# Starting one of two interleaved streams eight cycles late and letting it catch up, with a re-cut input stage, in a fused attention and graph kernel

## The chip, the cores and the metric

One NeuronCore of a Trainium2 chip runs the whole program. The metric is the device time of one execution in microseconds; lower is better.

## The reference, cut to what matters

x is 4096x128, adj is 4096x4096, all in float32.

```python
h = relu(layernorm(x))                                    # 4096x128
S = (h @ W_l) @ (h @ W_r).T                               # 4096x4096 scores
O = softmax(S) @ h @ W_h @ W_g
x = x + adj @ h + gamma * O                               # first pass over adj
h = relu(layernorm(x))
scale = sum(d_list * filt * d_list, axis=0)
x = x + adj @ (scale[:, None] * (adj @ (h @ weight))) + bias   # second and third use of adj
```

## The kernel before, in words

Every large product is made of three matmuls over values split into a high and a low half (`stat_hi`/`stat_lo` for h, `keyT_hi`/`keyT_lo` for the keys, `a_hi`/`a_lo` for adj, `pT_hi`/`pT_lo` for the probabilities): hi·hi, hi·lo and lo·hi.

The order of the work is written out by hand, once for each engine, as a loop over cycles n. The first 128 cycles (ONE = 128) are the first pass; 16 of them are one block of 512 rows (c = n // 16, and `at` = n % 16 counts within the block). After them comes the second pass over adj. All engines run the same cycles, tied by semaphores; each engine takes its instructions strictly in the order of its own loop, and an instruction that waits holds all behind it.

What happens in cycle n of the first pass:

- **Scores.** TensorE makes score piece n (`score_unit`, 6 matmuls, L874) in the PSUM pair `sco_ps`; VectorE moves it to SBUF with its row minimum (`score_move`, L437), which frees `sco_ps` for piece n+1. ScalarE takes the exponential (`exp_piece`, L692).
- **Probabilities**, eight and nine cycles behind the scores. TensorE transposes piece n-8 into `pT_ps` (`prob_turn`, 8 transposes, L885). ScalarE copies the high half (`prob_high`, L683), VectorE makes the low half (`prob_low`, L461), and TensorE uses them in cycle n+1 (`prob_use`, 6 matmuls, L898 to L900).
- **adj.** Unit n is a 128x1024 piece of adj. VectorE transposes it in 32x32 blocks in its cycle n-2 (`turn`, L457, TURN_AHEAD = 2), into one of three buffers `turned`. SyncE stores it back to HBM for the second pass (`keep`, L214). ScalarE makes the high half in its cycle n-1 (`high`, L679), GpSimd the low half (`low`, L326), and TensorE multiplies in cycle n (`unit`, 6 matmuls, L913 to L915). `a_hi` and `a_lo` have two buffers each, so `high` of unit n waits until unit n-2 has been multiplied.

Two loops matter for the change. ScalarE's, in each cycle, in this order (`high` is for the next cycle, the probabilities for eight cycles before):

```python
if 0 <= n + 1 < ONE:
    high(n + 1)          # waits: unit n-1 multiplied
...
prob_high(n - TR_LAG)    # waits: its transposes done
...
exp_piece(row // 4, row % 4, 1 - n % 2)
```

And TensorE's: `score_unit(n)`, `prob_use(n - 9)`, `prob_turn(n - 8)`, `unit(n)`. VectorE's order is `score_move(n)`, `turn(n + 2)`, the small work of the block, `prob_low(n - 8)`. The small work is spread over `at`: softmax coefficients at 1 and 2 (`coef_second`), the attention rows added at 3 and 10 (`att_add`, L500), the second layernorm at 11 and 12 (`norm_first`, `norm_second`, L516). TensorE has its own extras: `turn_rows` at 0, `att_rows` (L931) at 2 and 9, `queries` at 6, `norm_turn` at 13, `times_weight` at 14.

Ahead of the cycles lies a set-up: x comes in as two halves, VectorE takes statistics (L374) and moments, ScalarE the square root (L642); the first 8 tiles are normalised on VectorE (L412, L415), the next 8 on ScalarE (`x_norm`, L647). TensorE transposes h (`h_turn`, L839), ScalarE and VectorE split it into `keys` (`key_high` L656, `key_low` L391), and the first queries are made (L845 to L847). The second half of x goes through the same steps inside cycles 0 to 7, and score piece 8 waits for the last keys. The low half `stat_lo` of h is made on VectorE (L422 in the set-up, L595 in cycle 7).

## Time and profile before

| | |
|---|---|
| median of 3 runs | 1132.6 us (1127.48 to 1132.68) |
| profiled execution, its own time | 1134.83 us |
| its span, first to last instruction | 1133.0 us |
| TensorE matmul busy | 1061.4 us, 94% |
| VectorE, ScalarE, GpSimd busy | 75%, 63%, 29% |
| granted TensorE clock, mean | 0.989 of full |

The span is 1.8 us shorter than the execution's own time; the profiled execution is 2.2 us above the median of the runs. A line such as `L874` is the line of the kernel; "idle before" is the time for which the engine had nothing running ahead of the instruction, and the arrow names what released it.

### The profile page before, as it was taken

To read this page: it belongs to the slowest core of one execution; us is meant where nothing else is said; L and a number is where in the kernel's file an instruction comes from. 1 tells how busy PE (TensorE), PEld (TensorE's weight loads), DVE (VectorE), ACT (ScalarE), POOL (GpSimd) and SP (SyncE) were. 2 spreads that over 40 slices of the span, in tenths; PEclk is the share of its full clock that TensorE was granted. 3 is DMA by queue.
4 is the path that set the end of the run, shared out by engine and by line. 5 is a ranking of instruction groups with operands and counts; after the bars stand their busy time and mean duration, and the time that the engine had idled before them with its cause. 6 is when DMAs were issued, how large, how long until landed. Compare 5 with 4: busy or idle time off the path is not lost.

```text
span 1133.0 us, 14523 instructions
## 1 busy us (share of the span) xinstructions
PE 1061.4 (94%) x5248; PEld 875.4 (77%) x5248; DVE 849.1 (75%) x1203; ACT 716.1 (63%) x905; POOL 323.9 (29%) x147
## 2 busy tenths in 40 slices
PE   3679999999999999999999999988999999999968
PEld 2468887887887887887887887766888888888756
DVE  4867878878878878778778778558886666688856
ACT  3666666566666666666666656547885555577745
POOL 1454444444444445444444444101000000000000
PEclk9989999999999999999999999999999999999989
DMA  9858877877877887886886797449998676699961
GB/s 206 233 163 217 211 198 202 207 211 197 214 211 194 218 221 183 216 225 182 209 229 186 200 236 263 166 162 427 430 384 313 251 286 245 229 367 405 377 252 38
DMA packets 120663, 270.93 MB, mean 239 GB/s; under 512 B 7952, under 2 KB 94736, under 8 KB 113168
## 3 DMA queue, kind: packets, MB, share of 16 engines
q1 hardware_dynamic: 113952, 267.41, 76.5%
q10 hardware_dynamic: 6640, 2.59, 1.0%
q8 instruction: 42, 0.69, 0.3%
q14 instruction: 29, 0.24, 0.1%
HBM read 195.00 MB, written 74.97 MB: 238 GB/s over the span
## 4 chain that ended last, share of the span: by engine, by line
PE 81%; DVE 10%; issue 3%; DMA 2%; ACT 2%; POOL 1%; ACTq 1%; SPq 0%; DVEq 0%; POOLq 0%
PE bank L874 13%; PE bank L885 9%; PE bank L898 5%; PE bank L980 5%; PE bank L982 5%; PE bank L981 5%; PE bank L900 5%; PE bank L899 5%; PE bank L985 5%; PE bank L987 4%; PE bank L913 4%; PE bank L986 4%; PE bank L915 4%; PE bank L914 4%; DVE probT L461 2%
## 5 line engine op out<-in xcount | busy, mean ns | idle before, releaser
L326 POOL TENSOR_TENSOR asplit<-turned,asplit 128x1024 fp32r<-128x1024 f32 x128 | 307.1, 2399 | 373.3 <-ACT asplit L679 373.3
L683 ACT ACTIVATE probT<-bank 128x1024 fp32r<-128x1024 f32 x128 | 131.5, 1027 | 252.7 <-PE bank L885 252.7
L437 DVE TENSOR_SCALAR_CACHE_REDUCE slots<-bank 128x1024 f32<-128x1024 f32 x128 | 156.5, 1222 | 85.8 <-PE bank L874 85.8
L461 DVE TENSOR_TENSOR probT<-bank,probT 128x1024 fp32r<-128x1024 f32 x128 | 156.3, 1221 | 78.6 <-ACT probT L683 77.2
L874 PE MATMUL bank<-keys,qsplit 128*128 128x512 f32 x768 | 202.3, 399 | 5.8 <-DVE keys L391 2.5
L874 PEld LDWEIGHTS bank<-keys,qsplit 128*128 128x128 f32 x768 | 143.3, 190 | 37.6 <-DVE slots L437 3.2
L457 DVE STREAM_TRANSPOSE turned<-adj_raw 128x1024 f32<-128x1024 f32 x128 | 158.9, 1242 | 0.3 <-issue 0.3
L692 ACT ACTIVATE slots<-slots,small 128x1024 f32<-128x1024 f32 x128 | 146.3, 1143 | 1.6 <-DVE small L444 1.5
L679 ACT ACTIVATE asplit<-turned 128x1024 fp32r<-128x1024 f32 x128 | 134.2, 1049 | 9.2 <-DVE turned L457 4.7
L885 PEld LDWEIGHTS bank<-ident,slots 128*128 128x128 f32 x1024 | 120.3, 141 | 17.1 <-issue 0.2
L885 PE MATMUL bank<-ident,slots 128*128 128x128 f32 x1024 | 133.4, 273 | 0.0
L913 PE MATMUL bank<-asplit,stat_hi 128*128 128x512 f32 x256 | 112.1, 438 | 10.9 <-POOL asplit L326 10.9
L898 PE MATMUL bank<-probT,stat_hi 128*128 128x512 f32 x256 | 104.2, 407 | 16.9 <-DVE probT L461 16.8
L915 PE MATMUL bank<-asplit,stat_lo 128*128 128x512 f32 x256 | 101.6, 397 | 0.0
L914 PE MATMUL bank<-asplit,stat_hi 128*128 128x512 f32 x256 | 101.1, 395 | 0.0
L542 DVE TENSOR_TENSOR asplit<-slots,asplit 128x1024 fp32r<-128x1024 f32 x66 | 79.7, 1223 | 28.5 <-ACT asplit L742 25.4
L900 PE MATMUL bank<-probT,stat_lo 128*128 128x512 f32 x256 | 100.6, 393 | 0.0
L899 PE MATMUL bank<-probT,stat_hi 128*128 128x512 f32 x256 | 100.1, 391 | 0.0
L742 ACT ACTIVATE asplit<-slots 128x1024 fp32r<-128x1024 f32 x66 | 69.4, 1060 | 26.2 <-PE bank L987 19.1
L898 PEld LDWEIGHTS bank<-probT,stat_hi 128*128 128x128 f32 x256 | 47.9, 187 | 40.3 <-DVE probT L461 30.7
L542 DVE TENSOR_TENSOR asplit<-adj_raw,asplit 128x1024 fp32r<-128x1024 f32 x48 | 58.1, 1222 | 18.6 <-ACT asplit L742 17.0
L742 ACT ACTIVATE asplit<-adj_raw 128x1024 fp32r<-128x1024 f32 x48 | 50.4, 1059 | 29.1 <-PE bank L987 12.9
(153 smaller groups left out, 1784.1 us busy)
## 6 DMA issues: line engine op xcount, KB each, us to landing
slots<-adjT SPq DMA_DIRECT2D x33, 2048.0 KB, 10.1
adj_raw<-in_adj_dram SPq DMA_DIRECT2D x128, 512.0 KB, 8.4
adjT<-turned SPq DMA_DIRECT2D x128, 512.0 KB, 4.7
adj_raw<-adjT SPq DMA_DIRECT2D x23, 2048.0 KB, 9.9
xw_dram<-xw_new SPq DMA_DIRECT2D x14, 256.0 KB, 8.1
slots<-in_x_dram SPq DMA_DIRECT2D x8, 256.0 KB, 8.1
xb<-in_x_dram SPq DMA_DIRECT2D x32, 64.0 KB, 2.6
x_dram<-xb SPq DMA_DIRECT2D x8, 256.0 KB, 5.3
```

What stands on the lines that cost most here:

```text
L326: nc.gpsimd.tensor_tensor(a_lo[n % 2], turned[n % NT], a_hi[n % 2].bitcast(f32), ALU.subtract)\
L437: nc.vector.tensor_scalar(slot[slot_of[b][j][i]], sco_ps[:, :], -1.0, None, ALU.mult, ALU.min, accum_out=pmin[:, v:v + 1]).then_inc(sco_ou ...
L457: nc.vector.transpose(dst, src).then_inc(adj_turned, 1)
L461: nc.vector.tensor_tensor(pT_lo, pT_ps[:, :], pT_hi.bitcast(f32), ALU.subtract).then_inc(pT_lo_ok, 1)
L874: last = mm(sco_ps[:, 512 * f:512 * (f + 1)], a, k[:, col:col + 512], start=s, stop=e)
L885: last = tr(pT_ps[:, 512 * k + P * j:512 * k + P * (j + 1)], slot[slot_of[b][j][i]][:, col:col + P], ident[:, :])
L898: mm(pv_ps, stat_hi[:, t, :], hi, start=v == 0 and k == 0, stop=False)
L899: mm(pv_ps, stat_hi[:, t, :], lo, start=False, stop=False)
L900: last = mm(pv_ps, stat_lo[:, t, :], hi, start=False, stop=v == GB - 1 and k == 1)
L913: mm(acc_ps, stat_hi[:, t, :], hi, start=n % UNITS == 0 and k == 0, stop=False)
L914: mm(acc_ps, stat_hi[:, t, :], lo, start=False, stop=False)
L915: last = mm(acc_ps, stat_lo[:, t, :], hi, start=False, stop=n % UNITS == UNITS - 1 and k == 1)
```

## The change

Three things are changed together.

1. The adj stream of the first pass starts in cycle 8 instead of 0. The list `first_cycle` says in which cycle a unit is multiplied: unit n in cycle n + 8 - n // 15. Every 15 units the lag shrinks by one, so eight cycles hold two units: cycles 22, 36, 50, 64, 78, 92, 106 and 120 (units 14 and 15, 29 and 30, ..., 119 and 120). Unit 127 is again in cycle 127. `turn`, `keep`, `high`, `low` and `unit` all follow this list, with the same distances as before. The rows of a block are taken out of PSUM, transposed and added (`acc_take`, `turn_rows`, `rows_add`) when the block's last unit is done, now behind the first attention half.
2. The set-up takes x as two quarters and a half. The first 16 tiles are all normalised on ScalarE; of the second half, 12 tiles on ScalarE, 4 at a time in cycles 2 to 4, and 4 on VectorE in cycle 2. Steps on the keys 4 to 7 follow one in each cycle. The table of the square root is asked for ahead of time. The 21 late small loads move from ScalarE's queue to SyncE's, ahead of the first load of adj.
3. `stat_lo` is made on GpSimd: two parts ahead of the late loads' work, two ahead of the first `low`.

The diff, cut to its core:

```diff
     TR_LAG, PV_LAG = 8, 9
-    TURN_AHEAD, HI_AHEAD = 2, 1
+    TURN_AHEAD = 2
+    FIRST_LAG = 8
...
+        first_cycle = [n + FIRST_LAG - n // (ONE // FIRST_LAG - 1) for n in range(ONE)]
+
+        def first_units(n):
+            return [u for u in range(ONE) if first_cycle[u] == n]
+
+
+        first_done = {first_cycle[UNITS * c + UNITS - 1] + 1: c for c in range(BLOCKS)}
+
+        add_cycle = {max(n + 1, UNITS * (c + 1) + 4): c for n, c in first_done.items()}
...
+            for g in range(2):
+                for q in range(NQ):
+                    sp.dma_start(xs[SQ * q:SQ * (q + 1), 8 * g:8 * g + 8, :], xq[0, q][:, 8 * g:8 * g + 8])\
+                      .then_inc(x_in[g], 16)
             for q in range(NQ):
-                sp.dma_start(xs[SQ * q:SQ * (q + 1), 0:HT, :], xq[0, q]).then_inc(x_in[0], 16)
+                sp.dma_start(xs[SQ * q:SQ * (q + 1), HT:TILES, :], xq[1, q]).then_inc(x_in[2], 16)
+            for t, w in ((wh_sb, w_h), (wg_sb, w_g), (w1_sb[:, :], weight)):
+                sp.dma_start(t, w[:, :]).then_inc(late_in, 16)
+            sp.dma_start(gamma_sb[:, :], gamma[None, :].to_broadcast([P, 1])).then_inc(late_in, 16)
+            sp.dma_start(bias_sb[:, :], bias[None, :].to_broadcast([P, D])).then_inc(late_in, 16)
+            for t, w in ((dl, d_list), (fl, filt)):
+                for h in range(2):
+                    for q in range(NQ):
+                        sp.dma_start(t[HT * h:HT * (h + 1), :, SQ * q:SQ * (q + 1)],
+                                     w.rearrange("j (h q b s) -> h q b j s", h=2, q=NQ, s=SQ)[h, q]).then_inc(late_in, 16)
             load(0, range(NQ))
-            for q in range(NQ):
-                sp.dma_start(xs[SQ * q:SQ * (q + 1), HT:TILES, :], xq[1, q]).then_inc(x_in[1], 16)
             load(1, range(NQ))
             for n in range(-TURN_AHEAD, ONE + 16):
-                u = n + TURN_AHEAD
-                if u < ONE:
+                for u in first_units(n + TURN_AHEAD):
...
+            def stat_low(g):
+                pool.wait_ge(stat_hi_ok, g + 1)
+                ts = slice(8 * g, 8 * g + 8)
+                nc.gpsimd.tensor_tensor(stat_lo[:, ts, :], xs[:, ts, :], stat_hi[:, ts, :].bitcast(f32), ALU.subtract)\
+                  .then_inc(stat_lo_ok, 1)
+
+            for g in range(2):
+                stat_low(g)
...
             nc.gpsimd.tensor_tensor(srow, srow, fl[:, 2, :], ALU.add).then_inc(srow_ok, 1)
+            for g in range(2, 4):
+                stat_low(g)
             for n in range(-1, ONE + 16):
-                if n + 1 < ONE:
-                    low(n + 1)
+                for u in first_units(n + 1):
+                    low(u)
...
             dve.wait_ge(x_in[0], 16 * NQ)
-            x_stats(0, 0, HT)
-            x_moments(0)
+            x_stats(0, 8)
+            x_moments(0, 8)
             dve.wait_ge(pe_setup, 2)
             link(nc.vector.tensor_copy(g_hi[:, :], misc[1][:, 0:D]))
             nc.vector.tensor_tensor(g_lo[:, :], misc[1][:, 0:D], g_hi[:, :].bitcast(f32), ALU.subtract)\
               .then_inc(products_ok, 1)
-            x_rstd(0)
-            for t in range(HT // 2):
-                nc.vector.tensor_scalar(xs[:, t, :], xs[:, t, :], xmom[:, 2, t:t + 1], xmom[:, 1, t:t + 1],
-                                        ALU.subtract, ALU.mult).then_inc(norm_ok, 1)
-            dve.wait_ge(norm_ok, HT // 2)
-            nc.vector.tensor_scalar(xs[:, 0:HT // 2, :], xs[:, 0:HT // 2, :], 0.0, None, ALU.max).then_inc(relu_ok, 1)
-            for g in range(4):
+            x_rstd(0, 0, 8)
+            dve.wait_ge(x_in[1], 16 * NQ)
+            x_stats(8, HT)
+            x_moments(8, HT)
+            key_low(0)
+            x_rstd(1, 8, HT)
+            for g in (1, 2, 3):
                 key_low(g)
             query_low(0)
-            for g in range(2):
-                dve.wait_ge(stat_hi_ok, g + 1)
-                ts = slice(8 * g, 8 * g + 8)
-                nc.vector.tensor_tensor(stat_lo[:, ts, :], xs[:, ts, :], stat_hi[:, ts, :].bitcast(f32), ALU.subtract)\
-                  .then_inc(stat_lo_ok, 1)
 
...
             def rows_add(c):
                 dve.wait_ge(rows_raw, c + 1)
-                dve.wait_ge(xb_in[c % 2], 16 * NQ * (c // 2 + 1))
+                dve.wait_ge(att_ok, 2 * c + 1)
                 r = xb_all[:, c % 2]
                 nc.vector.tensor_tensor(r, misc[0].rearrange("p (j d) -> p j d", j=CT), r, ALU.add).then_inc(rows_ok, 1)
 
             def att_add(c, g):
                 dve.wait_ge(att_raw, 2 * c + g + 1)
                 if g == 0:
+                    dve.wait_ge(xb_in[c % 2], 16 * NQ * (c // 2 + 1))
+                else:
                     dve.wait_ge(rows_ok, c + 1)
-                else:
-                    dve.wait_ge(att_ok, 2 * c + 1)
...
-                if 0 <= n + TURN_AHEAD < ONE:
-                    turn(n + TURN_AHEAD)
+                for u in first_units(n + TURN_AHEAD):
+                    turn(u)
 
                 if n == 0:
-                    dve.wait_ge(x_in[1], 16 * NQ)
-                    x_stats(1, HT, HT + HT // 2)
+                    dve.wait_ge(x_in[2], 16 * NQ)
+                    x_stats(HT, HT + HT // 2)
                 if n == 1:
-                    x_stats(1, HT + HT // 2, TILES)
+                    x_stats(HT + HT // 2, TILES)
+                    x_moments(HT, TILES)
                 if n == 2:
-                    x_moments(1)
+                    x_rstd(2, HT, TILES)
+                    for t in range(TILES - 4, TILES):
+                        nc.vector.tensor_scalar(xs[:, t, :], xs[:, t, :], xmom[:, 2, t:t + 1], xmom[:, 1, t:t + 1],
+                                                ALU.subtract, ALU.mult).then_inc(norm_ok, 1)
+                    dve.wait_ge(norm_ok, 4)
+                    nc.vector.tensor_scalar(xs[:, TILES - 4:TILES, :], xs[:, TILES - 4:TILES, :], 0.0, None, ALU.max)\
+                      .then_inc(relu_ok, 1)
                 if n == 3:
-                    x_rstd(1)
...
-                if n == 6:
-                    key_low(4)
-                    key_low(5)
-                if n == 7:
-                    key_low(6)
-                    key_low(7)
-                    for g in (2, 3):
-                        dve.wait_ge(stat_hi_ok, g + 1)
-                        ts = slice(8 * g, 8 * g + 8)
-                        nc.vector.tensor_tensor(stat_lo[:, ts, :], xs[:, ts, :], stat_hi[:, ts, :].bitcast(f32),
-                                                ALU.subtract).then_inc(stat_lo_ok, 1)
+                if 4 <= n < 8:
+                    key_low(n)
...
                         if at == 1:
-                            rows_add(c)
                             coef_first(c)
                         if at == 2:
                             coef_second(c)
                         if at == 3:
                             att_add(c, 0)
+                        if n in add_cycle:
+                            rows_add(add_cycle[n])
...
             for t, w in ((wl_sb, w_l), (wr_sb, w_r)):
                 act.dma_start(t, w[:, :]).then_inc(wlr_in, 16)
-            for t, w in ((wh_sb, w_h), (wg_sb, w_g), (w1_sb[:, :], weight)):
-                act.dma_start(t, w[:, :]).then_inc(late_in, 16)
-            act.dma_start(gamma_sb[:, :], gamma[None, :].to_broadcast([P, 1])).then_inc(late_in, 16)
-            act.dma_start(bias_sb[:, :], bias[None, :].to_broadcast([P, D])).then_inc(late_in, 16)
...
             act.wait_ge(ident_ok, 2)
-            x_std(0)
+
+            nc.scalar.activation(small[:, 138:139], eps_sb[:, 0:1], ACT.Sqrt, bias=eps_sb[:, 0:1])
+            act.wait_ge(xvar_ok, 1)
+            x_std(0, 8)
             act.wait_ge(rstd_ok, 1)
-            x_norm(HT // 2, HT)
-            for g in range(4):
-                key_high(g)
-            act.wait_ge(relu_ok, 1)
+            x_norm(0, 8)
+            act.wait_ge(xvar_ok, 2)
+            x_std(8, HT)
+            key_high(0)
+            key_high(1)
+            act.wait_ge(rstd_ok, 2)
+            x_norm(8, HT)
+            act.wait_ge(h_act, 8)
             stat_high(0)
+            key_high(2)
+            key_high(3)
             query_high(0)
-            act.wait_ge(h_act, HT // 2)
+            act.wait_ge(h_act, HT)
             stat_high(1)
...
             for n in range(-1, CYCLES + 4):
-                if n >= 16 and n % 16 == 0 and n <= ONE:
-                    acc_take(n // 16 - 1)
-                if 0 <= n + 1 < ONE:
-                    high(n + 1)
+                if n in first_done:
+                    acc_take(first_done[n])
+                for u in first_units(n + 1):
+                    high(u)
+                if n == 2:
+                    act.wait_ge(rstd_ok, 3)
+                    x_norm(HT, HT + 4)
                 if n == 3:
-                    act.wait_ge(rstd_ok, 2)
-                    x_norm(HT, HT + HT // 2)
+                    x_norm(HT + 4, HT + 8)
+                    key_high(4)
                 if n == 4:
-                    x_norm(HT + HT // 2, TILES)
+                    x_norm(HT + 8, HT + 12)
+                    key_high(5)
                 if n == 5:
-                    act.wait_ge(h_act, HT // 2 + HT)
+                    act.wait_ge(h_act, HT + 8)
                     stat_high(2)
+                    key_high(6)
+                if n == 6:
+                    act.wait_ge(h_act, HT + 12)
+                    act.wait_ge(relu_ok, 1)
                     stat_high(3)
-                if n == 6:
-                    key_high(4)
-                    key_high(5)
-                if n == 7:
-                    key_high(6)
                     key_high(7)
...
-                if n == 2:
-                    x_std(1)
+                if n == 1:
+                    act.wait_ge(xvar_ok, 3)
+                    x_std(HT, TILES)
...
             for g in range(4):
-                if g < 2:
-                    pe.wait_ge(relu_ok, 1)
-                else:
-                    pe.wait_ge(h_act, HT // 2)
+                pe.wait_ge(h_act, 4 * g + 4)
                 h_turn(g)
             pe.wait_ge(products_ok, 2)
...
-                if 0 <= c < BLOCKS and at == 0:
-                    pe.wait_ge(acc_out, c + 1)
-                    wait(pe, xw_lo_ok, c)
+                if n in first_done:
+                    pe.wait_ge(acc_out, first_done[n] + 1)
+                    wait(pe, xw_lo_ok, first_done[n])
                     turn_rows(0)
                 y = n - ONE
                 if y - 1 in done_at:
                     rows2(done_at[y - 1][0])
-                if n < ONE:
-                    unit(n)
-                elif y < TWO:
+                for u in first_units(n):
+                    unit(u)
+                if 0 <= y < TWO:
                     unit2(y)
                 if n == 2:
                     pe.wait_ge(late_in, 16 * LATE_LOADS)
@@ -1027,16 +1051,14 @@
                 if n == 4:
                     pe.wait_ge(products_ok, 3)
                     mm(misc[0][:, 2 * D:3 * D], wT[:, 2, :], wg_sb, start=True, stop=True).then_inc(pe_setup, 1)
-                if n == 5:
-                    pe.wait_ge(h_act, HT // 2 + HT)
-                    for g in (4, 5):
-                        pe.wait_ge(keyT_done, g - 3)
-                        h_turn(g)
-                if n == 6:
-                    pe.wait_ge(keyT_done, 3)
-                    h_turn(6)
-                    pe.wait_ge(products_ok, 4)
-                    h_turn(7)
+                if 2 <= n < 6:
+                    g = n + 2
+                    if g < 7:
+                        pe.wait_ge(h_act, 4 * g + 4)
+                    else:
+                        pe.wait_ge(relu_ok, 1)
+                    pe.wait_ge(keyT_done, g - 3)
+                    h_turn(g)
                 if n < ONE and at == 6 and c + 2 < BLOCKS:
                     if c < 0:
                         pe.wait_ge(q_split, 1)
```

## Rows read from the trace of the kernel before

**Rows 1.** Page, part 1: busy us (share of the span) xinstructions.

```profile
PE 1061.4 (94%) x5248; PEld 875.4 (77%) x5248; DVE 849.1 (75%) x1203; ACT 716.1 (63%) x905; POOL 323.9 (29%) x147
```

**Rows 2.** Windows: stretch, length, busy of PE, PEld, DVE, ACT, POOL, clock, DMA.

```profile
26.00:73.00 47.00, 32.21 (x119) 24.18 (x119) 32.32 (x64) 33.55 (x52) 21.36 (x9) 0.89 0.81 211
73.00:85.00 12.00, 10.41 (x44) 8.17 (x45) 11.23 (x12) 4.06 (x6) 5.75 (x2) 0.86 0.51 147
85.00:720.00 635.00, 625.64 (x3314) 522.50 (x3312) 497.80 (x781) 408.79 (x545) 288.75 (x124) 1.00 0.79 211
```

**Rows 3.** Waits between 85 and 720 us: us in total, times, longest.

```profile
PEld bank L898 <- DVE probT L461: 18.4, 28, 1.6
```

**Rows 4.** Timeline of TensorE, cycles 10 and 11: start us, us, what.

```profile
85.55 1.53 PE L874 MATMUL bank<-keys,qsplit 128*128 128x512 f32 x6
...
90.56 1.54 PE L874 MATMUL bank<-keys,qsplit 128*128 128x512 f32 x6
91.94 0.39 PE L898 MATMUL bank<-probT,stat_hi 128*128 128x512 f32 x1
...
95.33 0.39 PE L915 MATMUL bank<-asplit,stat_lo 128*128 128x512 f32 x1
```

**Rows 5.** Timeline of ScalarE in cycle 11.

```profile
94.38 1.03 ACT L683 ACTIVATE probT<-bank 128x1024 fp32r<-128x1024 f32 x1 [1.91 <-PE bank L885]
95.31 1.14 ACT L692 ACTIVATE slots<-slots,small 128x1024 f32<-128x1024 f32 x1
...
96.43 1.05 ACT L679 ACTIVATE asplit<-turned 128x1024 fp32r<-128x1024 f32 x1
```

**Rows 6.** Timeline of VectorE, cycles 11 and 12.

```profile
95.44 1.23 DVE L461 TENSOR_TENSOR probT<-bank,probT 128x1024 fp32r<-128x1024 f32 x1 [0.68 <-ACT probT L683]
97.11 1.23 DVE L437 TENSOR_SCALAR_CACHE_REDUCE slots<-bank 128x1024 f32<-128x1024 f32 x1 [0.45 <-PE bank L874]
...
98.26 1.24 DVE L457 STREAM_TRANSPOSE turned<-adj_raw 128x1024 f32<-128x1024 f32 x1
100.42 1.22 DVE L461 TENSOR_TENSOR probT<-bank,probT 128x1024 fp32r<-128x1024 f32 x1 [0.92 <-ACT probT L683]
```

**Rows 7.** Timeline, 33 to 38 us: unit 0's last matmul, `high` of unit 2.

```profile
35.77 0.63 PE L915 MATMUL bank<-asplit,stat_lo 128*128 128x512 f32 x1
...
36.50 1.06 ACT L679 ACTIVATE asplit<-turned 128x1024 fp32r<-128x1024 f32 x1 [4.38 <-PE bank L915]
```

**Rows 8.** Groups of VectorE, 85 to 720 us: count, busy us, mean ns, idle before.

```profile
L500 DVE SCALAR_TENSOR_TENSOR xb<-bank,small,xb 128x128 f32<-128x128 f32 x56 | 15.2, 333 | 0.0
L516 DVE TENSOR_SCALAR hn<-xb,small 128x128 f32<-128x128 f32 x28 | 15.0, 593 | 0.3
```

**Rows 9.** Timeline of VectorE in the set-up.

```profile
8.83 3.19 DVE L374 BATCH_NORM_STATS2 uT<-slots 128x6 f32<-128x128 f32 x16 [2.08 <-DMA slots<-in_x_dram]
...
22.67 0.69 DVE L391 TENSOR_TENSOR keys<-bank,keys 128x512 fp32r<-128x512 f32 x1 [0.16 <-ACT keys L656]
```

**Rows 10.** Timeline of ScalarE in the set-up.

```profile
13.39 1.28 ACT L642 ACT_TABLE_LOAD   x1 [13.39 <-DVE uT L369]
...
15.53 3.19 ACT L647 ACTIVATE slots<-slots,uT 128x128 f32<-128x128 f32 x8 [0.53 <-DVE uT L385]
```

**Rows 11.** Timeline of TensorE, 26 to 80 us.

```profile
26.54 2.93 PE L874 MATMUL bank<-keys,qsplit 128*128 128x512 f32 x6 [1.41 <-DVE qsplit L397]
...
58.65 0.80 PE L913 MATMUL bank<-asplit,stat_hi 128*128 128x512 f32 x1 [5.92 <-POOL asplit L326]
...
73.35 2.09 PE L874 MATMUL bank<-keys,qsplit 128*128 128x512 f32 x6 [2.53 <-DVE keys L391]
```

**Rows 12.** Timeline, 15 to 50 us: the same small VectorE operation alone, and beside GpSimd.

```profile
15.32 0.17 DVE L385 SCALAR_TENSOR_TENSOR uT<-uT 128x16 f32<-128x16 f32 x1
...
47.02 2.38 POOL L326 TENSOR_TENSOR asplit<-turned,asplit 128x1024 fp32r<-128x1024 f32 x1 [2.77 <-ACT asplit L679]
...
48.35 1.08 DVE L385 SCALAR_TENSOR_TENSOR uT<-uT 128x16 f32<-128x16 f32 x1
```

35 lines of the change are left out of this document (14 added, 21 removed).

## The prediction

> **What bounds the kernel now.** I read the busy shares first, then the windows, then the waits, then one cycle engine by engine. TensorE is busy for 94% of the span [rows 1]. The windows show where it is not: from 26 to 73 us, cycles 0 to 7, it works 32.2 of 47.0 us, part of it at the half clock; from 73 to 85 us, cycles 8 and 9, 10.4 of 12.0; from 85 to 720 us 625.6 of 635.0 [rows 2]. So the first pass has two parts: a start in which the engines wait for each other, and 118 cycles in which TensorE is the bound. In that second part the longest wait is the load of the first weights of `prob_use` for `prob_low`, 28 times, 18.4 us in all [rows 3].
>
> The reader should see how tight that chain is. A plain cycle takes 90.56 - 85.55 = 5.01 us, and six matmuls take 91.94 - 90.56 = 1.38 us of it [rows 4]. Count cycle 11 from its start at 90.56. The transposes end, and `prob_high` starts at +3.82 (94.38) [rows 5]; `prob_low` follows at +4.88 and ends at +6.11 (95.44 + 1.23) [rows 6]; `prob_use` of the next cycle is due at 5.01 + 1.38 = +6.39, its weights a little before. Between the transposes and that use, TensorE has only one unit of adj and one score piece to do, 2.76 us, against some 2.4 us of ScalarE and VectorE. There are 0.1 to 0.2 us to spare: whatever delays `prob_high` reaches TensorE nearly whole.
>
> **The start.** Set-up: the first quarter of x is half the bytes of the first half, which landed at 8.83 us [rows 9]; I put the quarter at 6.0 us, an estimate, between 5 and 7.5. From there statistics of 8 tiles 1.6 (half of 3.19), moments 1.4 (12.02 to 13.39), root and reciprocal 0.9 without the table load of 1.28, which now lies ahead, 8 normalisations on ScalarE 3.2, root, two `key_high`, one `key_low` and the second reciprocal 2.2, 8 more normalisations 3.2 [rows 9, 10]. Then `stat_high`, as large as a `high`, 1.05 [rows 5], two `key_high` 1.2, `key_low` 0.7, and 3.2 us for the queries, as before (23.36 to 26.54) [rows 9, 11]. The sum is 18.6, so score 0 starts near 24.6 instead of 26.5. The 16 normalisations in a row on ScalarE eat most of what the early quarter gives. The 21 late loads and the later load of adj on SyncE cost nothing: adj is first wanted in cycle 6, and the late loads in cycle 2; if they came last of all they would hold TensorE in cycle 2.
>
> Cycles 0 to 7 then have no adj on any engine. The floor of a cycle is score, then move, in turn: 1.54 + 1.23 and the hand-overs, 3.0 us, or 2.93 + 1.23, 4.3 us, at the half clock [rows 4, 6, 11]. Eight are 24 to 34 us. On top, each `h_turn` of the second half waits on TensorE in front of the next score, for normalisations that stand on ScalarE behind a root, two table loads and exponentials: about 3 us in cycle 2, and up to 1.5 in 3 and 4. The last key is ready after the move and a transpose of cycle 7. Followed step by step this gives cycle 8 at 58 us with the full clock throughout and at 64 with the half clock; I take 61 (73.35 before [rows 11]). Cycles 8 and 9 took 12.2 us (73.35 to 85.55), with VectorE busy for 11.2 of 12.0 [rows 2], two parts of `stat_lo` among that, which GpSimd now makes beside cycles 5 and 6; I take 11.8, 12.2 still being possible. Cycle 10 starts near 73, not 85.55: **12.5 us gained**, between 9.5 and 17.5.
>
> `stat_lo` on GpSimd has a side to it. A small VectorE operation with two SBUF inputs took 0.17 us alone and 1.08 us beside a `low`, ending when that ended [rows 12]. The sum does not move, because in cycles 5 and 6, where these parts fall, VectorE reads one input from PSUM or has only one; unhidden it would be up to 2.4 us once. The Trainium skill ("SBUF — State Buffer", "Who interferes with whom") states that VectorE and GpSimd share a pair of ports that is locked for a whole instruction when VectorE has two SBUF inputs; by that rule, the trace agrees.
>
> **The catch-up.** Eight cycles d hold two units, a and b. Count from the start of cycle d-1 in the steady state, with nothing else in it.
>
> 1. ScalarE's loop has `high(a)` and `high(b)` in cycle d-1, ahead of `prob_high`. `a_hi` has two buffers, so `high(b)` waits for unit a-1, which TensorE multiplies at the end of this very cycle d-1, after the transposes. Its last matmul ends at +5.16 (95.33 + 0.39 = 95.72) [rows 4]. That such a wait is real shows in the start: `high` of unit 2 sat idle 4.38 us and began 0.1 us after unit 0 had ended [rows 7].
> 2. `high(b)` runs 5.26 to 6.31, `prob_high` 6.31 to 7.34 instead of 3.82 to 4.85, `prob_low` 7.37 to 8.60 [rows 5, 6]. `prob_use` of cycle d starts at 8.65 instead of 6.39: **2.3 us** of stall.
> 3. From the start of `prob_use` to the end of a unit's last matmul are 3.78 us (91.94 to 95.72) [rows 4]. Unit a is done at 12.43. ScalarE's next `high`, for unit b+1, waits for just that, and holds the next `prob_high`: `high` to 13.6, `prob_high` to 14.6, `prob_low` to 15.9. TensorE in the meantime does unit b and the score of d+1 and is at `prob_use` at 15.0: **0.9 us**.
> 4. The six matmuls of unit b themselves, 1.38 us. They were in cycles 0 to 7 before; all of them come back here, on the path.
>
> That is 4.6 us for each pair and 36.6 for eight. GpSimd keeps up: it has `high(a)` early and needs 2.4 us for each [rows 12].
>
> Then VectorE: in cycle d-2 it has two `turn`. In an even cycle, as all eight are, it sat idle 0.92 us ahead of `prob_low` [rows 6]; 1.24 more makes `prob_low` 0.3 late. Where the cycle has block work too (34 with `coef_second`, 76 with `norm_second`, 4 x 0.59, 90 with `att_add`, 4 x 0.33 [rows 8]) the whole 1.2 counts. In 62 the weight matmuls cover it. Sum 3 x 1.2 + 4 x 0.3 = 4.8; bounds 0 and 10. Against it: TensorE's extras behind the units in five of the cycles concerned (`norm_turn`, `att_rows` twice, `times_weight`, `queries`) cover 0.5 to 0.9 each (eight transposes take 5.01 - 3 x 1.38 = 0.9, four half of it), less about 1.2 for ScalarE's own extras in two. And VectorE already makes TensorE wait, 18.4 us or 2.3 a block [rows 3], most of it behind the second layernorm at 11 and 12; cycles 92 and 93 fall there, and I let the new stalls take in 1.6 of it. Together -4. Moving `acc_take`, `turn_rows` and `rows_add` changes neither counts nor the path; their cover is the same cycle of TensorE, and a single one uncovered would cost 0.6 us. **37 us lost**, between 29 and 43. The hand-over to the second pass, from cycle 120, is as before but for its place in time.
>
> **Sum.** 1134.8 (the profiled execution's own time) - 12.5 + 37 = 1159.3. That execution lies 2.2 us above the median of the runs, so against the median it is 1157; I say 1158.
>
> **Rivals.**
>
> - *Clock lost at each stall.* TensorE fell to half of its clock after a wait of 2.53 us: six matmuls took 2.09 us where 1.54 is usual, and the window has a mean clock of 0.86 [rows 2, 4, 11]. The stalls of 2.3 us are nearly as long, though in dense work. A drop costs the time of the matmuls done at the low level, some 1.5 us; eight give 12: 1170. The Trainium skill ("TensorE: Matmul & The Clock Gate", "What's actually happening") states that the gate follows how busy the engine has lately been and halves the clock after idleness. By that rule, the trace agrees.
> - *The start gives nothing*, since the holds on `h_turn` take up what the missing units free. ScalarE has 33.6 of 47 us busy there [rows 2], which speaks for some of it. 1135 + 37 = 1172.
> - *The catch-up waits are covered.* If `prob_high` were not held (say unit a-1 ends before ScalarE comes to `high(b)`), only the matmuls would count: 11 us lost against 12.5 gained, 1133. Against it stand the order of the loops and rows 7.
> - *Faster: the start comes to its floor.* Cycle 8 at 24.6 + 24 = 49 us, cycle 10 at 60, 25 us gained. It decides only if a pair costs less than 25 / 8 = 3.1 us; with the waits half covered, 2.2 us a pair, 1135 - 25 + 18 = 1128, and with the matmuls alone 1121. For it: the units of adj are gone from all engines, and VectorE had 32.3 us of work in the 47 with them [rows 2]. Against it: the holds of `h_turn`.
>
> **How the numbers follow.** Main case 0.72; clock lost 0.08; start gives nothing 0.06; waits covered 0.08; floor of the start with cheap pairs 0.06. The main case's bounds are 9.5 to 17.5 gained and 29 to 43 lost, which leaves 1146 to 1168 on its own time at the ends that are likely together. The range 1143 to 1169 leaves out the two last cases and most of the second and third above it. A difference of 0.5% is 5.7 us and about what can be told. Slower by more than that: 0.86; within it 0.08; faster 0.06.
>
> **What would show it.** In the profile after: score 0 at 24 to 26 us; no adj matmul before cycle 8, which starts at 58 to 64; cycles of 6.4 us plus 2.3 us at 22, 36, 50 and so on, with the first weight load of `prob_use` waiting for `prob_low` about 2.3 us there and 0.9 in the next; eight new waits of some 3 us of the `high` line for the unit's last matmul; the wait total of rows 3 up by about 25 us. If ScalarE's `high` shows no waits for the adj matmuls, the prediction is wrong; if cycle 10 starts under 65 us, its gain is mis-sized.

## The result and the profile after

The kernel after the change takes **1152.9 us** (median of 5 runs, 1144.97 to 1155.66) against 1127.5 for the kernel before on the same chip: a ratio of **1.0216, interval 1.0167 to 1.0266**. It is slower, by 25 us. The forecast was 1158 with a range of 1143 to 1169.

The profiled execution of the kernel after is the lowest of its five, 1144.97 us with a span of 1143.1. Its shares, in the form of [rows 1]:

```profile
PE 1067.1 (93%) x5248; PEld 873.7 (76%) x5248; DVE 844.1 (74%) x1203; ACT 717.6 (63%) x911; POOL 332.3 (29%) x151
```

The counts say that the change moves work and hardly adds any; POOL has its four parts of `stat_lo`. The windows of the same execution, in the columns of [rows 2]: cycles 0 to 7, cycles 8 and 9, and from cycle 10 on.

```profile
26.00:57.00 31.00, 19.26 (x67) 12.74 (x65) 21.18 (x58) 21.45 (x38) 10.11 (x8) 0.94 0.49 101
57.00:66.00 9.00, 8.52 (x44) 6.95 (x45) 7.12 (x10) 4.75 (x6) 4.99 (x3) 1.00 0.41 146
66.00:738.00 672.00, 644.47 (x3361) 532.71 (x3359) 508.79 (x789) 415.86 (x551) 307.59 (x132) 0.99 0.79 212
```

The clock of 0.94 in the first row reads too high for these cycles: score pieces 0 to 3 take 2.9 us each, which is the half clock, and pieces 4 to 7 take 1.6. The start has lost 16 us and more; the stretch behind it has grown from 635 to 672 us for the same pieces of scores, and TensorE's busy time there only from 625.6 to 644.5, of which 11 are the eight units of six matmuls that were done earlier before. The start of a score piece is a clock for the whole kernel, since each cycle has one:

| score piece starts, us | before | after | difference |
|---|---|---|---|
| 0 | 26.54 | 23.75 | -2.8 |
| 8 | 73.35 | 57.48 | -15.9 |
| 10 | 85.55 | 66.48 | **-19.1** |
| 127 | 714.0 | 732.5 | +18.4 |
| end of the execution | 1134.8 | 1145.0 | +10.2 |

So 19.1 us are gained in the start, **37.5 lost** between pieces 10 and 127 (628.5 to 666.0 us), and 8.3 are gained again behind piece 127, where the change does nothing. Of that last term 5.8 us come from one place of the second pass, here in the trace of before and then of after (TensorE's timeline: start us, us, what, idle before it):

```profile
1096.42 0.79 PE L985 MATMUL bank<-probT,stat_hi 128*128 128x512 f32 x1 [9.08 <-DVE probT L542]
```

```profile
1107.58 0.79 PE L1009 MATMUL bank<-probT,stat_hi 128*128 128x512 f32 x1 [3.28 <-DVE probT L569]
```

VectorE was held behind a store of the output, by 10.27 us before and 4.50 after. The medians of the two kernels differ by 25 us and not by the 10 of these two executions, because the profiled one of before lies 7 us above the median beside which after was timed, and the one of after 8 us below its own. This wait differs from execution to execution; the repeat of the kernel after shows below what else does.

**The catch-up.** The waits between 66 and 738 us, in the columns of [rows 3]:

```profile
ACT asplit L702 <- PE bank L939: 63.0, 16, 5.8
...
PEld bank L922 <- DVE probT L488: 43.0, 42, 2.9
PE bank L922 <- DVE probT L488: 26.9, 27, 2.5
```

The first line is new: `high` waits for a unit's last matmul 16 times, two for each of the eight pairs. The second is the line of [rows 3], 18.4 us there, so +24.6. One pair shows the mechanism. TensorE around cycle 22, the first with two units:

```profile
127.53 0.39 PE L939 MATMUL bank<-asplit,stat_lo 128*128 128x512 f32 x1
127.76 1.52 PE L898 MATMUL bank<-keys,qsplit 128*128 128x512 f32 x6
...
131.30 0.50 PE L922 MATMUL bank<-probT,stat_hi 128*128 128x512 f32 x1 [2.02 <-DVE probT L488]
...
134.82 0.39 PE L939 MATMUL bank<-asplit,stat_lo 128*128 128x512 f32 x1
135.05 0.40 PE L937 MATMUL bank<-asplit,stat_hi 128*128 128x512 f32 x1
...
136.20 0.39 PE L939 MATMUL bank<-asplit,stat_lo 128*128 128x512 f32 x1
```

ScalarE in the same stretch:

```profile
128.02 1.06 ACT L702 ACTIVATE asplit<-turned 128x1024 fp32r<-128x1024 f32 x1 [3.34 <-PE bank L939]
128.98 1.00 ACT L706 ACTIVATE probT<-bank 128x1024 fp32r<-128x1024 f32 x1
...
135.31 1.06 ACT L702 ACTIVATE asplit<-turned 128x1024 fp32r<-128x1024 f32 x1 [4.20 <-PE bank L939]
136.27 1.01 ACT L706 ACTIVATE probT<-bank 128x1024 fp32r<-128x1024 f32 x1
```

And VectorE:

```profile
130.02 1.23 DVE L488 TENSOR_TENSOR probT<-bank,probT 128x1024 fp32r<-128x1024 f32 x1 [3.00 <-ACT probT L706]
...
137.32 1.22 DVE L488 TENSOR_TENSOR probT<-bank,probT 128x1024 fp32r<-128x1024 f32 x1 [3.78 <-ACT probT L706]
```

Read it in order. The unit before the pair ends at 127.53 + 0.39 = 127.92. The second `high` starts 0.1 us later, after 3.34 us of idle time, and the copy of the probabilities, whose input had long been ready, stands behind it until 128.98. The low half ends at 131.25, and the matmuls that use it start at 131.30 after 2.02 us. Then the same once more: unit a ends at 135.21, `high` starts at 135.31, `prob_high` at 136.27.

### The profile page after: what moved, and what is told of

Same layout as the page of the kernel before. It is cut to its first block, busy times and chain, and to the rows that moved or that the text cites. A ratio compares the mean times of both kernels' runs of the same rounds, so it can differ in the third digit from the quotient of the medians.

```text
span 1143.1 us, 14540 instructions
## 1 busy us (share of the span) xinstructions
PE 1067.1 (93%) x5248; PEld 873.7 (76%) x5248; DVE 844.1 (74%) x1203; ACT 717.6 (63%) x911; POOL 332.3 (29%) x151
## 4 chain that ended last, share of the span: by engine, by line
PE 80%; DVE 11%; ACT 5%; issue 2%; DMA 2%; ACTq 0%; POOL 0%; DVEq 0%
PE bank L898 12%; PE bank L909 9%; PE bank L922 6%; PE bank L1004 5%; PE bank L924 5%; PE bank L1009 5%; PE bank L923 5%; PE bank L1006 5%; PE bank L1005 5%; PE bank L1011 5%; PE bank L1010 5%; PE bank L939 4%; PE bank L937 4%; PE bank L938 4%; DVE probT L488 3%
## 5 line engine op out<-in xcount | busy, mean ns | idle before, releaser
L898 PE MATMUL bank<-keys,qsplit 128*128 128x512 f32 x768 | 204.7, 403 | 8.8 <-DVE slots L464 4.2
L715 ACT ACTIVATE slots<-slots,small 128x1024 f32<-128x1024 f32 x128 | 146.3, 1143 | 8.7 <-DVE small L471 8.6
L922 PE MATMUL bank<-probT,stat_hi 128*128 128x512 f32 x256 | 106.2, 415 | 34.6 <-DVE probT L488 34.6
L923 PE MATMUL bank<-probT,stat_hi 128*128 128x512 f32 x256 | 100.8, 394 | 0.0
L765 ACT ACTIVATE asplit<-adj_raw 128x1024 fp32r<-128x1024 f32 x48 | 50.4, 1059 | 21.9 <-PE bank L1011 12.8
```

The lines of the kernel that those rows point to most:

```text
L715: nc.scalar.activation(s, s, ACT.Exp, bias=nmax[:, c % 2, g, j:j + 1], scale=-1.0, accum_out=rpart[:, c % 2, e:e + 1]).then_inc(exp_ok, 1)
L898: last = mm(sco_ps[:, 512 * f:512 * (f + 1)], a, k[:, col:col + 512], start=s, stop=e)
L922: mm(pv_ps, stat_hi[:, t, :], hi, start=v == 0 and k == 0, stop=False)
L923: mm(pv_ps, stat_hi[:, t, :], lo, start=False, stop=False)
```

## The experiments

e1, e3, e4 and e7 stand against 29 runs of the kernel before on their chip (median 1124.0 us), the other four against 17 on theirs (1123.7); e2, e5 and e6 are single executions. Cycle starts are from the profiled execution of each, and gains and losses in them are against the one profiled execution of the kernel before. That one took 1134.8 us, 11 more than these medians, so the terms below don't add up to the ratios.

**e1_high_behind: the same change with ScalarE's loop in another order.** All work and every wait are kept; where a pair comes next, `high(b)` goes behind `prob_high`, and so does the next unit's `high` in the pair's own cycle.

```diff
+            def high_order(n):
+                us = first_units(n + 1)
+                if n >= TR_LAG and len(us) == 2:
+                    return us[:1], us[1:]
+                if n >= TR_LAG and len(first_units(n)) == 2:
+                    return [], us
+                return us, []
...
-                for u in first_units(n + 1):
+                ahead, behind = high_order(n)
+                for u in ahead:
                     high(u)
...
                     prob_high(n - TR_LAG)
+                for u in behind:
+                    high(u)
```

> The changed kernel with one thing moved on ScalarE: in the cycle ahead of a pair the `high` of the pair's second unit stands behind `prob_high`, and in the pair's own cycle the next unit's `high` does too. Main theory (ScalarE held at `high` delays the probabilities): the stalls go, of 2.3 and 0.9 us for a pair, 21 us in all as the changed kernel's trace has them, and with them the two drops of the clock in the first pass, 3 us. The pairs keep their eight times 1.38 us of matmuls. From cycle 10 to cycle 127 TensorE needs 13 to 15 us more than the kernel before, not 37.5; cycle 22 lasts 7.0 us, not 9.35; ratio to the kernel before 0.995 to 1.003. Rival A (the double transposes on VectorE and the extra matmuls are the bulk): cycle 22 stays above 9 us and the ratio above 1.015. Rival B (the wait only moves, to the low half on GpSimd ahead of the second unit): TensorE waits for GpSimd at the adj matmuls in cycles 22, 36, ... by 1 to 2 us each, ratio 1.007 to 1.015.

Measured: 1125.1 us, ratio 0.9979 (0.9945 to 1.0013). Score piece 10 starts at 68.7 us and 127 at 709.2: the catch-up costs **12.0 us** instead of 37.5, and a little less than the 13 to 15 expected. ScalarE around the same pair, then TensorE:

```profile
128.74 1.03 ACT L706 ACTIVATE probT<-bank 128x1024 fp32r<-128x1024 f32 x1 [1.88 <-PE bank L920]
...
130.19 1.06 ACT L702 ACTIVATE asplit<-turned 128x1024 fp32r<-128x1024 f32 x1 [0.42 <-PE bank L950]
```

```profile
129.93 1.54 PE L909 MATMUL bank<-keys,qsplit 128*128 128x512 f32 x6
131.31 0.39 PE L933 MATMUL bank<-probT,stat_hi 128*128 128x512 f32 x1
...
136.96 1.52 PE L909 MATMUL bank<-keys,qsplit 128*128 128x512 f32 x6
```

`prob_low` doesn't hold its use any more, which follows at 131.31 with no wait in front, and the cycle with both units takes 136.96 - 129.93 = 7.03 us, which is a plain one and 1.36. The waits between 68 and 710 us:

```profile
PEld bank L933 <- DVE probT L488: 19.8, 30, 1.3
...
ACT asplit L702 <- PE bank L950: 6.6, 16, 0.4
```

ScalarE's new wait has gone from 63.0 to 6.6 us, and TensorE's wait for `prob_low` from 43.0 to 19.8, where [rows 3] has 18.4. Nothing else was changed, so the place of `high` in the order is the whole of the loss but for the matmuls, 8 times 1.38 us, and 1.0 us in cycle 91. The 25.5 us that it cost hold the two falls of the clock behind its stalls, about 3 us. Piece 127 now starts 4.9 us earlier than in the profiled execution of before, but the timed runs show no gain over the kernel before.

**e2_b_only: one of the two moves.** Only `high(b)` goes behind `prob_high`; the next unit's `high` stays ahead of it. The edit, against e1:

```diff
                 if n >= TR_LAG and len(us) == 2:
                     return us[:1], us[1:]
-                if n >= TR_LAG and len(first_units(n)) == 2:
-                    return [], us
```

> Only the first half of the reordering: ScalarE's `high` of the pair's second unit goes behind `prob_high`, the `high` after the pair stays ahead of it. Main theory (two separate waits, each for its own unit): the 2.3 us in the pair's cycle are gone, the 0.9 us in the next cycle stay where nothing on TensorE covers them (37, 65, 107, 121): cycle 121 lasts 6.0 us as in the changed kernel, cycle 120 6.4; in all 4 to 6 us more than with both moved. Rival (one wait, which the first half cures): cycle 121 at 5.1 us.

Measured, one run: 1121.5 us. Cycle 22 costs 1.39 us more than before, as in e1; the 2.02 us stall is gone. But cycles 37, 65, 107 and 121 each take 0.91 to 0.95 us more than before, which e1 doesn't show, and cycles 8 to 127 together 5.8 us more than in e1 (the rest is mostly 0.9 in cycle 93 and 0.6 in 78). The line of ScalarE's wait stands between the 63.0 us of after and the 6.6 of e1:

```profile
ACT asplit L702 <- PE bank L948: 26.2, 16, 3.7
```

The two waits are separate, of two prices: about 2.3 and 0.94 us. That this execution as a whole is nevertheless 6.1 us shorter than the profiled one of e1 comes from behind piece 127, where it took 11.1 us less. (The 6.0 us expected for cycle 121 had left out that this cycle already takes 5.80 before; it took 6.75.)

**e3_lag_only: the late start alone**, with the set-up of the kernel before: x by halves, tiles 0 to 7 normalised on VectorE, `stat_lo` on VectorE, the late loads on ScalarE's queue. Two places of the edit, against the kernel after:

```diff
-x_in = [sem(f"x_in{i}") for i in range(3)]
+x_in = [sem(f"x_in{i}") for i in range(2)]
...
-            x_stats(0, 8)
-            x_moments(0, 8)
+            x_stats(0, 0, HT)
```

> The lag and its catch-up alone on the old set-up (x by halves, 8 tiles on VectorE, `stat_lo` on VectorE, late loads on ScalarE's queue). Main theory (the lag alone costs what its pairs cost, 37 us, and gives back only the units' share of the start): cycle 10 starts at 69 to 77 us, cycles 10 to 127 take 37 us more than before; ratio 1.020 to 1.027, a little above the changed kernel. Rival (the old set-up has no use for the room, since the holds on the transposes of h are the same): cycle 10 at 80 us or later, ratio over 1.027.

Measured: 1156.3 us, ratio 1.0276 (1.0231 to 1.0320). Score 0 starts at 26.7, 8 at 62.0, 10 at 74.2: the lag alone gives 11.3 us. Cycles 10 to 127 take 672.4 us, **43.9 more** than before: 6.9 more than expected, and 6.4 more than in the first profile of after. The lengths of the single cycles tell where the 6.4 come from: cycles 22, 50, 92 and 120 each take 1.6 us more than there. In these four the clock fell behind the wait, as it did in 36 and 64 in both executions. The repeat of the kernel after shows it best:

**e6_after_again: the kernel after, unchanged, once more.**

> The changed kernel unaltered, once more. In the run with the old set-up TensorE fell to the half clock behind six of the eight long stalls, in the changed kernel's profiled execution behind two, and each such pair took 1.5 us more. If the fall hangs on when the stall comes and not on the kernel, another execution has another number of them, between 0 and 8, and its stretch from cycle 10 to 127 is 34.5 us plus 1.5 us for each above the kernel before. If it is fixed by the kernel, there are two again and 37.5 us.

Measured, one run: 1158.3 us. Cycles 10 to 127 take **42.2 us** more than before, against 37.5 in the first profile. Windows around cycle 22 (columns of [rows 2]; the clock is the third from the end), then TensorE in them:

```profile
131.00:134.00 3.00, 0.98 (x4) 0.48 (x3) 1.61 (x2) 2.48 (x4) 2.35 (x1) 1.00 1.06 264
134.00:138.00 4.00, 4.00 (x17) 3.38 (x16) 1.91 (x3) 0.00 (x0) 0.00 (x0) 0.61 1.13 253
```

```profile
133.67 0.50 PE L922 MATMUL bank<-probT,stat_hi 128*128 128x512 f32 x1 [2.02 <-DVE probT L488]
...
135.39 1.91 PE L909 MATMUL bank<-ident,slots 128*128 128x128 f32 x8
...
136.95 0.77 PE L937 MATMUL bank<-asplit,stat_hi 128*128 128x512 f32 x1
```

The wait is the same 2.02 us as in the first profile of this kernel, but behind it the granted clock is 0.61 on average, and eight transposes take 1.91 us where they take 1.04 at full clock. Cycle 22 takes 1.6 us more than in the first profile. The clock fell like this behind five of the eight stalls here (22, 36, 50, 64, 92), behind two in the first profile (36, 64), behind six in e3 and behind four in e5 (36, 50, 64, 92). Every one of these falls stands behind a wait of TensorE of 2.0 to 2.5 us, of which each execution has six; the shorter ones, 1.55 us in 78 and 1.10 in 106, have none. In the other six profiled executions, e1 among them, TensorE has no wait of 2 us between pieces 10 and 127, and the clock never falls there. That is what was expected if the fall isn't fixed by the kernel: 34.5 us and 1.5 for each of five falls are 42.0. The start was hit as well: score piece 10 starts at 68.9 us instead of 66.5, with this window between:

```profile
56.00:63.00 7.00, 5.51 (x17) 4.64 (x18) 4.42 (x6) 2.79 (x4) 3.60 (x2) 0.53 0.20 77
```

So the kernel after gained 16.6 us at the start here and 19.1 in the first profile, and lost 42.2 and 37.5. (e1, e2 and e7, which start alike, gained 16.8, 17.5 and 17.0.) From this execution: 1134.8 - 16.6 + 42.2 - 2.1 (behind piece 127) = 1158.3. The first profile of the kernel after was a lucky one, with few falls of the clock and 4.50 us at the output store, where this one has 10.11.

**e4_setup_only: the new input stage and the new place of `stat_lo`, without the lag.**

```diff
-        first_cycle = [n + FIRST_LAG - n // (ONE // FIRST_LAG - 1) for n in range(ONE)]
+        first_cycle = list(range(ONE))
```

The first load of adj goes back ahead of the late loads, the last two parts of `stat_lo` behind `low` of cycle 6, and `h_turn(7)` to the bank that it had.

> The changed set-up without the lag: x by quarters, normalised on ScalarE, `stat_lo` on GpSimd, but unit n in cycle n as in the kernel before; the last two parts of `stat_lo` stand behind `low` of unit 7 on GpSimd, and adj's first load ahead of the late small loads. Main theory (most of the 19 us gained at the start come from the missing units, the set-up gives its 2.8 us at score 0 and some of the `stat_lo` time in cycle 8): cycle 10 starts at 77 to 83 us (85.5 before, 66.5 with the lag); ratio 0.993 to 0.998. Rival (the set-up carries the start): cycle 10 under 74 us, ratio under 0.99.

Measured: 1125.3 us, ratio 1.0000 (0.9969 to 1.0030). Score 0 starts at 23.5 us, but 8 at 73.0 (73.35 before) and 10 at 82.0. The three microseconds gained ahead of cycle 0 are gone by cycle 8, and one line of TensorE shows where:

```profile
49.95 1.11 PE L867 MATMUL bank<-ident,slots 128*128 128x128 f32 x4 [6.33 <-ACT slots L662]
```

`h_turn` waits 6.33 us for normalisations that stand on ScalarE behind `high`, exponentials and table loads. Piece 10 is 3.5 us early in this profile, 3.2 of them from cycles 8 and 9, and so inside the 77 to 83 expected; but the timed runs show nothing of it, and the ratio of 0.993 to 0.998 was missed. Within their interval of 0.3% either way the set-up alone is worth nothing. The lag alone gives 11.3 us, the two together 16.6 to 19.1: the lag is what takes ScalarE's other work out of the way of the normalisations.

**e5_stat_dve: the kernel after with `stat_lo` back on VectorE.**

```diff
-            for g in range(2):
-                stat_low(g)
...
-            for g in range(2, 4):
-                stat_low(g)
...
+            stat_low_dve(0)
+            stat_low_dve(1)
...
+                if n == 7:
+                    stat_low_dve(2)
+                    stat_low_dve(3)
```

> The changed kernel with `stat_lo` back on VectorE, two parts ahead of score piece 0's move and two in cycle 7. Main theory: the first two are hidden under score piece 0 (VectorE sat idle for 3.0 us there), the last two, 1.2 to 2.3 us each, delay the move of piece 8 and with it cycles 8 and 9; score 0 unchanged at 23.8 us, cycle 10 later by 1.5 to 4.5 us (66.5 in the changed kernel). Rival (GpSimd's part was no help, the port it shares cost as much): cycle 10 within 1 us of it.

Measured, one run: 1157.0 us; score 0 at 23.4, 8 at 57.4, 10 at 69.6. VectorE's own parts, first alone and then beside `low`:

```profile
23.22 2.35 DVE L450 TENSOR_TENSOR stat_lo<-slots,stat_hi 128x1024 fp32r<-128x1024 f32 x2
...
57.23 4.52 DVE L450 TENSOR_TENSOR stat_lo<-slots,stat_hi 128x1024 fp32r<-128x1024 f32 x2
```

The first two parts hide in the set-up. The last two take 4.52 us beside GpSimd instead of 2.35, and cycles 8 and 9 together take 12.2 us again, as before the change, against 9.0 in the first profile of after. Not all of these 3.2 us is the move, for the granted clock is 0.50 here from 59 to 62 us. The profile of e2, whose start is that of the kernel after, has the same 0.50 in the same window without the move, and its cycles 8 and 9 take 10.4 us. So about 1.4 us are the clock and **1.8 the move**. TensorE shows where they go, first here and then in e2:

```profile
63.55 1.66 PE L904 MATMUL bank<-keys,qsplit 128*128 128x512 f32 x6 [0.64 <-DVE slots L467]
65.81 0.50 PE L928 MATMUL bank<-probT,stat_hi 128*128 128x512 f32 x1 [0.61 <-DVE probT L491]
```

```profile
63.04 1.55 PE L907 MATMUL bank<-keys,qsplit 128*128 128x512 f32 x6
64.42 0.39 PE L931 MATMUL bank<-probT,stat_hi 128*128 128x512 f32 x1
```

The move of piece 8 and the next `prob_low` come late behind the two parts, and TensorE waits for each. The Trainium skill ("SBUF — State Buffer", "Who interferes with whom") calls the port pair of VectorE and GpSimd an exclusive lock; by that rule, the trace agrees: 2.35 us alone, 4.52 beside `low`.

**e7_at11: e1 with the pairs in a chosen cycle of the block.** The eight pairs fall in cycles 11, 27, 43 and so on, where TensorE waits for VectorE's second layernorm anyway.

```diff
-        first_cycle = [n + FIRST_LAG - n // (ONE // FIRST_LAG - 1) for n in range(ONE)]
+        first_cycle = []
+        for n in range(FIRST_LAG, ONE):
+            first_cycle += [n] * (2 if n % 16 == 11 else 1)
```

> As the run before (both `high` behind `prob_high`), and the eight pairs stand in cycles 11, 27, 43, ..., 123 in place of 22, 36, ..., 120: just ahead of the two cycles of each block in which TensorE waits for VectorE's second layernorm, 1.1 and 0.55 us in the kernel before. Main theory (the pair's remaining price is its matmuls alone, so they are cheapest where TensorE waits anyway): of 1.38 us a pair some 1.0 lies in the old wait; from cycle 10 to 127 TensorE needs 2 to 6 us more than the kernel before, ratio 0.984 to 0.992. Rival (VectorE is the bound around these cycles, and its second transpose, two cycles ahead, prolongs them as much): 12 us or more, ratio as in the run before or higher.

Measured: 1124.9 us, ratio 0.9977 (0.9942 to 1.0012); the catch-up costs 13.0 us, one more than in e1. Cycle 27 takes 1.35 us more than before and cycle 28 1.08 less, so the wait there is covered as I had hoped; but cycle 29 takes 1.19 more. VectorE in cycle 28, first in the kernel before and then here, and TensorE here:

```profile
180.93 1.22 DVE L437 TENSOR_SCALAR_CACHE_REDUCE slots<-bank 128x1024 f32<-128x1024 f32 x1
...
183.40 2.19 DVE L516 TENSOR_SCALAR hn<-xb,small 128x128 f32<-128x128 f32 x4
```

```profile
166.29 1.23 DVE L466 TENSOR_SCALAR_CACHE_REDUCE slots<-bank 128x1024 f32<-128x1024 f32 x1 [0.62 <-PE bank L911]
...
168.77 2.94 DVE L545 TENSOR_SCALAR hn<-xb,small 128x128 f32<-128x128 f32 x4
171.63 1.21 DVE L490 TENSOR_TENSOR probT<-bank,probT 128x1024 fp32r<-128x1024 f32 x1
```

```profile
169.72 1.54 PE L911 MATMUL bank<-keys,qsplit 128*128 128x512 f32 x6
...
172.90 0.50 PE L935 MATMUL bank<-probT,stat_hi 128*128 128x512 f32 x1 [1.64 <-DVE probT L490]
```

In the kernel before VectorE has no idle time from its move of piece 27 to beyond the use of cycle 29, so it is the bound there. Here its move of piece 28 waits 0.62 us for a score piece that the pair has made late, and `norm_second` takes 2.94 us instead of 2.19. Together that is 1.4 us, by which `prob_low` and the use in cycle 29 come later: what cycle 28 gives, cycle 29 takes back. My theory was wrong, and the rival's figure, 12 us or more, right. Its reason, the second transpose two cycles ahead, isn't what is seen: cycles 25 and 26 take what they took before. Why `norm_second` is longer was not tested.

**e8_early_half: e7, with the second half of x handled in the set-up.** The second half of x has landed at 13.4 us, and in the kernel after nothing touches it before cycle 0. Here its statistics stand between the key splits of the set-up, its root and 12 of its normalisations on ScalarE ahead of the first exponential, and `h_turn(4)` to `(7)` come in cycles 0 to 3.

```diff
-            for g in (1, 2, 3):
-                key_low(g)
+            key_low(1)
+            dve.wait_ge(x_in[2], 16 * NQ)
+            x_stats(HT, TILES)
+            key_low(2)
+            key_low(3)
+            x_moments(HT, TILES)
...
             stat_high(1)
+            act.wait_ge(rstd_ok, 3)
+            x_norm(HT, HT + 12)
...
-                if 2 <= n < 6:
-                    g = n + 2
+                if 0 <= n < 4:
+                    g = n + 4
```

> Both `high` behind `prob_high`, the pairs at cycles 11, 27, ... as before, and the second half of x drawn into the set-up: its statistics and moments on VectorE while that waits for the first keys, root and 12 normalisations on ScalarE ahead of the first exponential, so that the transposes of h go in cycles 0 to 3 and the keys in cycles 1 to 5. Main theory (the start is now held by the normalisation chain: TensorE waited 2.9, 0.7 and 1.2 us for it, and 3.2 us for the last key): score 0 within 0.7 us of 23.8; cycle 8 at 49 to 54 us instead of 58; cycle 10 at 60 to 64; 5 to 8 us faster than the two kernels with `high` moved; ratio 0.989 to 0.995. Rival (score and move, at the half clock, are the floor already): cycle 8 no earlier than 56 us and the ratio above 0.995.

Measured: **1115.7 us, ratio 0.9903 (0.9869 to 0.9937)**, the only version here that is faster than the kernel before beyond its interval, by 8.0 us between the medians. Score piece 8 starts at 49.4 us and 10 at 58.4, 1.6 us ahead of the early end of what was expected; the catch-up costs 12.8. By the ratios it is some 8 us faster than e1 and e7, where 5 to 8 were expected. The rival, cycle 8 no earlier than 56 us, is ruled out. For comparison the start of the kernel after, TensorE's timeline (L866 is `h_turn`):

```profile
23.75 2.93 PE L898 MATMUL bank<-keys,qsplit 128*128 128x512 f32 x6 [1.41 <-DVE qsplit L429]
...
38.56 0.80 PE L866 MATMUL bank<-ident,slots 128*128 128x128 f32 x4 [2.92 <-ACT slots L661]
...
42.66 0.66 PE L866 MATMUL bank<-ident,slots 128*128 128x128 f32 x4 [0.73 <-ACT slots L661]
43.25 1.64 PE L898 MATMUL bank<-keys,qsplit 128*128 128x512 f32 x6
...
46.25 0.66 PE L866 MATMUL bank<-ident,slots 128*128 128x128 f32 x4 [1.15 <-ACT slots L661]
...
57.48 1.66 PE L898 MATMUL bank<-keys,qsplit 128*128 128x512 f32 x6 [3.24 <-DVE keys L423]
```

And of this kernel:

```profile
23.39 2.93 PE L901 MATMUL bank<-keys,qsplit 128*128 128x512 f32 x6 [1.41 <-DVE qsplit L431]
26.11 1.06 PE L869 MATMUL bank<-ident,slots 128*128 128x128 f32 x4
27.64 2.43 PE L901 MATMUL bank<-keys,qsplit 128*128 128x512 f32 x6 [0.47 <-DVE slots L471]
...
31.39 1.66 PE L901 MATMUL bank<-keys,qsplit 128*128 128x512 f32 x6 [0.89 <-DVE slots L471]
...
49.37 1.63 PE L901 MATMUL bank<-keys,qsplit 128*128 128x512 f32 x6 [1.42 <-DVE slots L471]
```

The holds of `h_turn` are gone, and each piece now waits only for VectorE's move of the one before: from cycle 2 on about 3.0 us a cycle, the floor of the forecast. From piece 0 to piece 8 are 26.0 us here and 33.7 in the kernel after. There the cycles without a hold take 4.25 us at the half clock and 2.96 at full, four of each make 28.8, and so the holds cost 4.9. The other 2.9 us are mostly the clock, which is back at full for piece 2 here (1.66 us) and for piece 4 there (1.64). That the earlier rise comes from the missing holds is not shown.

## Why the forecast came near, and where it missed

**The side and the cause were right.** Two waits of ScalarE's `high` behind TensorE's units were named ahead, with their place and their prices, 2.3 and 0.9 us, and the matmuls themselves with 1.38. A plain pair, cycles 120 and 121, costs 3.64 + 0.94 = 4.58 us against the 4.6 forecast; TensorE's wait for `prob_low` rises by 24.6 us against "about 25". e1 takes both waits out and leaves 12.0 us, e2 takes one out. *Waits covered*, as the change stands, is ruled out by the 63.0 us in ScalarE's line. (The signs named eight waits of `high`; there are sixteen, because the second wait of each pair is one of the same line.)

**The gain of the start was mis-sized.** The term was 12.5 us, between 9.5 and 17.5; it is 19.1 in one profile, outside, and 16.6 in the other. Three parts. Score piece 0 starts at 23.75, not 24.6. Cycle 8 starts at 57.5, below the 58 to 64 given. The clock isn't the reason: 61 had half of the cycles at the half clock, and so it was. The term that was too large is the holds: they cost 4.9 us in cycles 0 to 7, where 61 - 24.6 and a floor of four cycles of 4.3 and four of 3.0 leave 7. And cycles 8 and 9 take 9.0 us, where I took 11.8. Of those two the profile had shown why they were long, VectorE busy 11.2 of 12.0 us [rows 2] with two parts of `stat_lo` in it, and TensorE's mean clock of 0.86. I let the first go and then kept the sum. After: VectorE busy 7.1 of 9.0, the clock 1.00. By e5 and e2 the first was worth 1.8 us and the second 1.4.

**The catch-up's total was right in the first profile, by terms that were not.** It was 37, between 29 and 43, and came to 37.5. But the term for VectorE's double `turn`, 4.8 us, was nearly all wrong: only cycle 91, behind the `turn` pair of 90, shows it, with 1.02 us. Behind 34 and 76, where I had counted 1.2 each, the cycles take what they took before. In its place stands the clock: two falls of some 1.6 us each here. Without them the loss would have been 34.3, which is eight pairs of 4.58, the 1.0 of cycle 91, and 3.3 us covered, where the sum had 4.

**The rival *clock lost at each stall* was under-weighted.** I gave it 0.08 as a case of its own, all eight or none. It is none of both: the clock fell behind 2, 5, 6 and 4 of eight such stalls in four executions, at about the price that the rival had, 1.6 us. The median of the kernel after lies 8 us above its first profile for that reason in part.

**What was luck.** The sum forecast a difference of 37 - 12.5 = 24.5 us, and the medians differ by 25.4. Of that, the price of a pair is understood. The rest are errors that nearly cancel: the start gained 4 to 7 us more, the double `turn` cost 3.8 less, and the clock cost 3 to 8 that weren't in the sum. The sum also gave 1157 against the median, and 1158 was said without a reason for the last microsecond.

**The start gives nothing** is ruled out for the change as a whole, but it is just what happens to the set-up alone (e4). **The floor of the start** was not reached by the change (cycle 8 at 57.5 against 49 for the floor) and is reached by e8 at 49.4. With the cheap pairs of e1 that rival's arithmetic comes true in the profiled executions, 27.2 us gained and 12.8 lost, so 14.4 us by piece 127. The medians show 8.0 of them; the profiled execution of before was a long one, and how much of the difference lies in its start isn't known.

**The tail** was taken as equal in both. In the profiled executions it differs by 8.3 us, which no part of the sum had; a sum made against one execution carries that execution's accidents. The ten profiled executions run the same code behind piece 127, and its length goes with VectorE's wait for one output store: 416.6 to 419.0 us where it is 10.1 to 10.3 (before, e1, e5, e6), 410.7 to 411.6 where it is 4.4 to 4.6 (after, e3, e4), 405.4 to 407.8 where it is 2.4 or less (e2, e7, e8). It isn't fixed by the kernel: after and e6 are the same.

**What stays open.** Why the clock falls behind one stall of 2.02 us and not behind the next of the same length isn't settled. What makes the wait at the output store 10.3, 4.5 or under 2.4 us wasn't experimented on, nor was the longer `norm_second` of e7.

## What to carry to other kernels

On an engine that takes its instructions in order, a prefetch that waits for a buffer must stand behind the copy that the critical engine needs next, or it passes its wait on; when a stream gets a second unit in a cycle, look up which buffer that unit needs and when it comes free. Placed so, work that is put off cost little more here than its own matmuls (12.0 us for eight units, 1.5 each, instead of 4.6), and putting it off paid only once the start that it cleared was used by pulling its longest dependent chain forward. A stall of 2 us on TensorE is to be priced with a chance that the clock falls behind it: 17 of 24 here, at 1.6 us each.
